# Causal mask added by VectorE in PSUM, and value products of four heads interleaved

## The diff under test

The 128x128 mask is no longer accumulated onto the diagonal blocks by a matmul with the identity. Instead VectorE adds it, in place in PSUM, to the four diagonal blocks of a pair in one instruction, and waits for that before it takes the maxima. The scores of the last 128 queries (256 columns) are computed before those of the first 128. The value products are done once per two pairs, in the odd turns, in the order block by block over the four heads instead of head by head; each head writes other 32 partitions of the output bank.

```diff
@@ -256,6 +256,7 @@
         up_ready, silu_ready, h_ready, hT_ready, hT_copied, down_done = (sem(n) for n in (
             "up_ready", "silu_ready", "h_ready", "hT_ready", "hT_copied", "down_done"))
         chosen_step = sem("chosen_step")
+        masked_ready = sem("masked_ready")
         dve_waited, pool_waited = sem("dve_waited"), sem("pool_waited")
         y2_ready, ystep, yvar_ready, yrstd_ready, out_ready, stored = (sem(n) for n in (
             "y2_ready", "ystep", "yvar_ready", "yrstd_ready", "out_ready", "stored"))
@@ -867,6 +868,11 @@
 
                 k0, k1 = pair_heads(p)
                 dve.wait_ge(scores_ready, b * PAIRS + p + 1)
+                diagonal = ps[:, k0:k1, :].rearrange("p g (x n) -> p g x n", x=2)[:, :, :, 0:P]
+                nc.vector.tensor_tensor(diagonal, diagonal,
+                                        maskb[:, :].unsqueeze(1).unsqueeze(1).to_broadcast([P, 2, 2, P]),
+                                        ALU.add).then_inc(masked_ready, 1)
+                dve.wait_ge(masked_ready, b * PAIRS + p + 1)
                 for t in range(TB):
                     lo, hi = (0, P) if t == 0 else (P, 3 * P)
                     nc.vector.reduce_max(negmax.rearrange("p (u g t) -> p u g t", g=2, t=TB)[:, p % 4, :, t],
@@ -1318,17 +1324,13 @@
                 if p == 6:
 
                     pe.wait_ge(w_free[w.side("qk", 3)], w.after("qk", 3))
-                for t in range(TB):
+                for t in (1, 0):
                     lo, hi = (0, P) if t == 0 else (P, 3 * P)
 
                     for g in range(k0, k1):
                         rows = slice(g * DH, (g + 1) * DH)
-                        nc.tensor.matmul(ps[:, g, lo:hi], qkT[rows, hg, 0, t * P:(t + 1) * P],
-                                         qkT[rows, hg, 1, 0:(t + 1) * P], start=True, stop=False)
-
-                    for g in range(k0, k1):
-                        last = nc.tensor.matmul(ps[:, g, hi - P:hi], identb[:, :], maskb[:, :],
-                                                start=False, stop=True)
+                        last = nc.tensor.matmul(ps[:, g, lo:hi], qkT[rows, hg, 0, t * P:(t + 1) * P],
+                                                qkT[rows, hg, 1, 0:(t + 1) * P], start=True, stop=True)
                 last.then_inc(scores_ready, 1)
 
             def transpose_probs(b, h, w):
@@ -1340,16 +1342,18 @@
                                                probs[:, h % 8 // G, h % G, k * P:(k + 1) * P], ident[:, :])
                 last.then_inc(pT_ready, 1)
 
-            def weigh(h, w):
-
-                g, cols = h % G, slice(h * DH, (h + 1) * DH)
-                pe.wait_ge(w_free[w.side("pT", h)], w.after("pT", h))
-                hg = h // G
-                out = ps[g * DH:(g + 1) * DH, O0 + hg // 2, hg % 2 * N:(hg % 2 + 1) * N]
-                nc.tensor.matmul(out[:, 0:P], vS[:, 0, cols], probsT[:, g, 0:P], start=True, stop=True)
-                nc.tensor.matmul(out[:, P:N], vS[:, 0, cols], probsT[:, g, P:2 * P], start=True, stop=False)
-                nc.tensor.matmul(out[:, P:N], vS[:, 1, cols], probsT[:, g, 2 * P:3 * P],
-                                 start=False, stop=True).then_inc(pv_done, 1)
+            def weigh(hg, w):
+
+                hs = range(hg * G, hg * G + G)
+                for h in hs[-2:]:
+                    pe.wait_ge(w_free[w.side("pT", h)], w.after("pT", h))
+                for k in range(3):
+                    for h in hs:
+                        g, cols = h % G, slice(h * DH, (h + 1) * DH)
+                        out = ps[g * DH:(g + 1) * DH, O0 + hg // 2, hg % 2 * N:(hg % 2 + 1) * N]
+                        last = nc.tensor.matmul(out[:, 0:P] if k == 0 else out[:, P:N], vS[:, k // 2, cols],
+                                                probsT[:, g, k * P:(k + 1) * P], start=k < 2, stop=k != 1)
+                last.then_inc(pv_done, G)
 
             def transpose_attn(j, w):
 
@@ -1419,15 +1423,15 @@
                             pe.wait_ge(xn_ready, b)
                             for t in range(TB):
                                 transpose_x1(b - 1, t, w)
-                    if p == 4 and first:
+                    if p == 5 and first:
 
 
                         pe.wait_ge(wstep, 7)
-                    if p in (0, 4) and not first:
+                    if p in (1, 5) and not first:
 
                         pe.wait_ge(attnT_copied, b * 2 - 1 + p // 4)
-                    weigh(2 * p, w)
-                    weigh(2 * p + 1, w)
+                    if p % 2 == 1:
+                        weigh(p // 2, w)
                 if not final:
 
                     for t in range(TB):
```

## What the kernel has to compute

```python
B, N, C = x.shape                      # 8, 256, 512
H, D = (NUM_HEADS, HEAD_DIM)           # 16, 32
qkv = _bitlinear(x, w_qkv).reshape(B, N, 3, H, D)
q, k, v = (qkv[:, :, 0], qkv[:, :, 1], qkv[:, :, 2])
attn = jnp.einsum('bnhd,bmhd->bhnm', q, k) * SCALE
causal = jnp.tril(jnp.ones((N, N), dtype=bool))
attn = jnp.where(causal, attn, NEG)
attn = jax.nn.softmax(attn, axis=-1)
out = jnp.einsum('bhnm,bmhd->bnhd', attn, v).reshape(B, N, C)
return _bitlinear(out, w_proj)         # both operands quantised by row and by matrix
```

## Where the time went without the edit

| what | value |
|---|---|
| median of 3 runs | 909.19 us (906.81 to 910.32) |
| the profiled execution | 909.34 us, span 907.6 us |
| TensorE busy over the span | 832.3 us (92%) |
| VectorE, ScalarE busy over the span | 580.4 us (64%), 427.7 us (47%) |
| 130 to 160 us, within the attention: TensorE, VectorE, ScalarE busy | 29.28, 17.38, 19.36 us of 30 |
| granted TensorE clock in that stretch | 1.00 |
| the reciprocal taken once per batch (L879), three of them | at 221.2 to 299.0 us, two batches apart: 38.9 us per batch |

### Profiler output for the unedited kernel

The page is one execution under the profiler, slowest core; times in us unless marked ns, Lnnn a source line. Parts: engine busy times, 40 slices in busy tenths (PEclk is TensorE's granted clock), DMA queues, the critical chain, the costliest instruction groups (busy, mean ns, idle before and its releaser), DMA issues.

```text
span 907.6 us, 14996 instructions
## 1 busy us (share of the span) xinstructions
PE 832.3 (92%) x5044; PEld 552.7 (61%) x5044; DVE 580.4 (64%) x933; ACT 427.7 (47%) x1156; POOL 327.5 (36%) x252
## 2 busy tenths in 40 slices
PE   1899999999999983999999999948999999999997
PEld 0576666666666651777777777745565565555543
DVE  4356475664657538889998899863644655555344
ACT  5667667676766662222222222133563454464343
POOL 0000203021130226699999999840120211102000
PEclk9899999999999995999999999967999999999999
DMA  9899500000000003056231332329000000000000
GB/s 349 326 295 284 154 0 0 0 0 0 0 0 0 1 1 105 4 134 141 76 104 53 103 95 61 122 35 151 13 13 12 12 23 12 12 23 12 12 24 24
DMA packets 35532, 63.15 MB, mean 70 GB/s; under 512 B 1744, under 2 KB 12112, under 8 KB 34992
## 3 DMA queue, kind: packets, MB, share of 16 engines
q1 hardware_dynamic: 20096, 37.62, 12.4%
q0 software_dynamic: 15408, 25.17, 11.8%
HBM read 64.72 MB, written 23.23 MB: 97 GB/s over the span
## 4 chain that ended last, share of the span: by engine, by line
PE 75%; issue 7%; ACT 6%; DVE 5%; POOL 5%; DMA 1%; SPq 0%; ACTq 0%; POOLq 0%; DVEq 0%
PE ps L1485 19%; PE ps L1561 9%; PE ps L1326 7%; PE ps L1339 5%; PE ps L1590 4%; PE ps L1553 4%; PE ps L1582 3%; PE ps L1295 3%; PE ps L1349 3%; PE ps L1330 3%; PE ps L1489 3%; PE ps L1351 3%; PE ps L1350 2%; PE ps L1379 2%; PE ps L1304 2%
## 5 line engine op out<-in xcount | busy, mean ns | idle before, releaser
L1485 PE MATMUL ps<-kvh,toep 128*128 128x512 f32 x576 | 187.0, 406 | 7.4 <-DVE kvl L1037 7.4
L1561 PE MATMUL ps<-w,x2Tb 128*128 128x512 bf16 x512 | 133.4, 386 | 3.2 <-issue 3.2
L1485 PEld LDWEIGHTS ps<-kvh,toep 128*128 128x128 f32 x576 | 107.6, 189 | 45.6 <-DVE kvl L1037 13.0
L688 ACT ACTIVATE kvh<-kv 128x1024 fp32r<-128x1024 f32 x64 | 54.1, 847 | 170.8 <-POOL kv L432 170.8
L726 ACT ACTIVATE silu<-ps,route 128x256 f32<-128x256 f32 x128 | 60.8, 475 | 144.0 <-PE ps L1561 144.0
L432 POOL TENSOR_TENSOR kv<-x1T,ctxT 128x1024 f32 (+1 forms) x64 | 125.6, 1979 | 5.3 <-issue 5.1
L872 DVE TENSOR_REDUCE small<-ps 128x2 f32<-128x256 f32 (+1 forms) x128 | 65.3, 552 | 94.8 <-PE ps L1330 93.8
L1485 PE MATMUL ps<-kvl,toep 128*128 128x512 f32 x288 | 113.1, 393 | 0.0
L1163 DVE SCALAR_TENSOR_TENSOR hrow<-ps,route,silu 128x256 bf16<-128x256 f32 x128 | 61.6, 481 | 80.2 <-ACT silu L726 79.6
L580 ACT ACTIVATE probs<-ps,small 128x128 f32<-128x128 f32 (+1 forms) x256 | 104.5, 436 | 3.9 <-DVE small L872 2.7
L588 ACT ACTIVATE probsT<-ps 128x384 f32<-128x384 f32 x128 | 56.5, 490 | 78.0 <-PE ps L1339 77.8
(11 more groups left out here) (169 smaller groups left out, 1474.7 us busy)
## 6 DMA issues: line engine op xcount, KB each, us to landing
toep_dram<-k_dram SPq DMA_DIRECT2D x1, 16384.0 KB, 65.9
toep<-toep_dram POOLq DMA_DIRECT2D x16, 1024.0 KB, 5.8
w<-w_t POOLq DMA_DIRECT2D x3, 2048.0 KB, 15.5
ctxT<-ctx_t SPq DMA_DIRECT2D x1, 4096.0 KB, 30.1
out<-orow SPq DMA_DIRECT2D x16, 256.0 KB, 2.0
x<-x SPq DMA_DIRECT2D x1, 3584.0 KB, 20.6
wstage<-wqkv_t SPq DMA_DIRECT2D x4, 768.0 KB, 7.1
diag_dram<-kpad SPq DMA_DIRECT2D x1, 2048.0 KB, 71.1
```

The costliest lines, as they stand in the source:

```text
L1485: last = nc.tensor.matmul(bank(s * C + lc), toep[:, q, hh % 2, part, block_], moving[:, s, mc, :], start=mc == 0 and n == 0, stop=mc == lc ...
L1561: last = nc.tensor.matmul(bank(UP + q % UNITS % 3), x2Tb[:, c, ds(t * P, P)], w13[:, e, c, :], start=c == 0, stop=c == C - 1)
```

## Expected

TensorE was taken as the bound for most of a 38.9 us batch. First and last batch were to gain 8 us together, six middle batches 2 us, giving 900 us, range 886 to 914; faster by over 0.5% had 0.62.

## On the chip

The kernel now needs 1.3% more time.

| kernel | time, us (median) | ratio to before, 95% interval |
|---|---|---|
| before, in the same comparison | 909.76 (906.81 to 911.61) | 1 |
| changed | 921.59 (919.19 to 922.94) | 1.013 (1.0092 to 1.0168) |

The change makes the kernel 1.3% slower, where 1% faster was forecast.

What follows compares the result with a forecast made beforehand.

Steps and rivals of the forecast that it cites:

- The step that failed: the clock: Attention: TensorE's savings were priced from rows of the kernel before; the prediction gave no term for a changing clock.
- The sum: Whole kernel: 8 us gained in the first and last batch plus 2 us in the six middle batches.
- The chain on VectorE: Pairs 0 to 3 of a batch: three mask additions put the next input's rounding some 1.7 us later.
- The middle batches: Six middle batches of the attention: TensorE's savings turn into waiting, so each gains only 0 to 0.5 us.
- TensorE's relief: Attention, per batch: TensorE 5.6 us lighter, 2.4 from the mask matmuls and 3.2 from interleaved value products.
- First and last batch: Attention's ends: no output to quantise in the first, no next input in the last; each gains 3 to 4 us.
- The forecast's own way to a slower kernel: Middle batches: addition with wait costs 1 us, VectorE's chain grows another 0.8 us, time 916 us; slower by over 0.5%: 0.18.
- The rival that fell: Even turns, theory from the follow-up: without value products nothing covers emptying the two working banks; no chance given.

## Looking back

### Why the prediction was wrong

The forecast was 900 us, 1% faster; measured were 921.6 us, 1.3% slower than the 909.8 of before.

**The main cause.** The attention goes batch by batch, and a batch has eight turns, one for each pair of heads. VectorE works without a stop from turn 0 into turn 3, where it quantises the last batch's output and the next batch's input between the maxima. The mask additions placed there (698 ns each) lengthen the chain that TensorE waits for, by 1.7 us in a batch at full clock, and TensorE, lighter and waiting, then loses its full clock. The location is shown: with the mask given back to TensorE in those four turns alone and left on VectorE in the other four, the kernel took 900.3 us; with the halves exchanged, 921.95 us. With the whole mask back on TensorE it took 898.6 us, so all additions together cost 23 us, 21.3 of them in turns 0 to 3.

**The step that failed: the clock.** The sum took TensorE's durations from a trace in which its clock was 1.00 in the attention, and held them for a kernel in which TensorE waits. In the changed kernel no middle batch had the full clock: it was 0.84 to 0.96, and the five full-length batches took 39.4 to 41.4 us, against 38.90 before. In one of them TensorE had been busy for 7.05 of 9 us when the granted clock fell to 0.50, its lower level of 1.2 GHz; the projection that followed, of four matmuls, took 1.89 us instead of 1.04. With 468 useless matmuls put into the idle places and nothing taken away, the kernel went from 921.6 to 911.0 us. Its full-length batches came in two kinds, two of 38.4 us at clock 1.00 and three of 39.9 to 40.0 us at 0.96. A fall of the clock costs 1.5 us there. The additions aren't the only thing that lowers it: with the mask left out altogether the clock was 0.91 to 0.95 in full-length batches, though that kernel took 890.9 us. The Trainium skill (TensorE: Matmul & The Clock Gate, "Part 1: The HAM clock gate") describes such a gate with two rates, which recent activity of TensorE opens; by that rule lighter work with waits can run slower than heavier work. The trace agrees: its short stretches show 0.50 and 1.00, or a mean of the two where the clock changes within one, and the added work raised the clock.

**The chain on VectorE: right in kind and size.** The forecast said that three additions put the next input's rounding 1.7 us later. At full clock the way from the first addition, or the first maxima where there is none, to the projection was 13.94 us before, 15.66 us with the additions and the useless matmuls (1.7 us more), and 13.71 us with the mask of those turns back on TensorE. An addition with its own wait took 0.73 us (155.54 to 156.27), where 0.75 was forecast. The forecast read TensorE's wait for the copy of the next input as 5.4 us in five times; that is the wait of its weight loads, the matmuls themselves waited 3.4 us in five. The middle batches were to gain 0 to 0.5 us each: at full clock, with the useless matmuls, one took 38.44 us against 38.90, 0.46 us less. For these batches the forecast described the kernel that would have kept its clock.

**TensorE's relief: right in kind, too small.** 5.6 us per batch were forecast: 2.4 for the mask matmuls, 3.2 for the value products. Measured from the start of a piece of work to the start of the next, at full clock, before and changed:

```profile
272.61 0.49 PE L1326 MATMUL ps<-qkT 32*128 32x128 f32 x4
...
274.01 1.04 PE L1295 MATMUL ps<-xqT,wqkv 128*128 128x256 bf16 x8
```

```profile
159.02 0.92 PE L1332 MATMUL ps<-qkT 32*128 32x256 f32 x8
159.88 1.05 PE L1301 MATMUL ps<-xqT,wqkv 128*128 128x256 bf16 x8
160.86 0.86 PE L1354 MATMUL ps<-probsT,vS 128*32 128x128 f32 x24
161.65 0.55 PE L1341 MATMUL ps<-ident,probs 128*128 128x128 f32 x3
```

The scores with their mask took 1.40 us per pair before and 0.86 after, and the value products of four heads 0.79 us where two pairs took 2.04. That is 8 times 0.54 plus 4 times 1.25, 9.3 us. The mistake may not be harmless: with the value products back in their old form, so with TensorE less relieved beside the same additions, the full-length batches had a clock of 0.92 to 1.00 instead of 0.84 to 0.96, and the kernel was 4.3 us faster. The Trainium skill (TensorE: Matmul & The Clock Gate, "Part 3: Packing small matmuls") says that matmuls on different tiles of the array run concurrently; the trace agrees, since the 24 passes of the value products, 277 ns each and on four groups of 32 columns, fitted into 0.79 us, while six passes of the transposes over the whole array, 285 ns each, took 0.87.

**First and last batch: wrong.** They were to gain 3 to 4 us each, and the sum took 8 us for both out of a gain of 10. The stretch up to the first reciprocal grew from 68.74 to 71.24 us (clock 0.95 to 0.86), and the last batch, in which VectorE has the least to do, from 34.65 to 38.04 us (clock 1.00 to 0.82). The clock is a part of it: with the useless matmuls the first stretch took 68.11 us and the last batch 33.23 us, at clocks of 0.95 and 1.00. But even so the two gain 0.6 and 1.4 us against the kernel before, not 6 to 8 together. Why so little was not taken apart.

**How the loss divides.** Of the 21.3 us between 921.6 us and 900.3 us (the mask of turns 0 to 3 back on TensorE), 10.6 came back with the useless matmuls, so about half at least is the clock. The rest is the chain itself, 38.44 against 37.13 us in full-length batches at full clock, so 1.3 us in each of five, and the falls of the clock that the useless matmuls didn't prevent, three of 1.5 us in those five and the lower clock, 0.91, of the shorter batch ahead of them. The two can't be added to the microsecond, since the useless work takes time of its own.

**The forecast's own way to a slower kernel.** It priced an addition with its wait at 1 us, the chain at 0.8 us more in each middle batch, and the kernel at 916 us. Six times 0.8 us on 900 give 905, not 916, and the addition with its wait took 0.73 us. That this figure lies nearest to the measured 921.6 is luck.

**The rival that fell.** The waits of TensorE in front of the transposes of the probabilities name the emptying of the working banks (attn, qkT, oqT), and the value products had stood before those transposes and covered it. The interleaved value products in their new place, with the mask on TensorE, gave 898.6 us, 1.2% under before. Those waits are real, but the new place alone loses no time. The mask on VectorE with the value products in their old place took 917.25 us, 1.1% over before. The two parts together are worse than their sum (921.6 against 909 + 8.2 - 10.4 = 907), which fits a relief of TensorE that turns into waiting and a lower clock.

### What to carry to other kernels

Before moving work from the busiest engine to one with idle time, look at where in the loop that idle time lies: the same additions cost 21.3 us in four turns and next to nothing in the other four. Move only what falls outside the receiver's unbroken runs; here half of the additions could stay on VectorE in a kernel 0.9% faster than before. They earned nothing there, though: with all of the mask on TensorE the kernel was 1.2% faster than before, and the gain was that of the interleaved value products. And when TensorE begins to wait, its durations of before no longer hold: read the granted clock batch by batch, and price the case in which it falls.

### What the runs showed of the hardware

TensorE lost its full clock without ever being idle for long. In the changed kernel it was busy for 7.05 of the 9 us before the granted clock fell to 0.50, the longest idle time of its matmuls there was 1.07 us, and one of 1.53 us had ended just before. With the mask back on TensorE the clock fell too in some batches, once after it had been busy for 8.17 of 9 us:

```profile
153.30:162.30 9.00, 8.17 (x91) 5.34 (x88) 8.58 (x23) 7.26 (x29) 0.00 (x0) 1.00 0.00 0
```

At 31.2 of 37.1 us busy, with the mask of turns 0 to 3 on TensorE, it kept the full clock through every batch of the profiled execution. At 32.5 of 38.4 us, with the useless matmuls, it kept it in one batch, and in the next, with the same instructions, it didn't. The busy share over a batch alone doesn't tell which.

Useless matmuls (468 of them) made a kernel faster, by 10.6 us.
